# Reordering a block attention's turns and its opening, and the last expert layer's products

## The chip, the cores and the metric

The kernel runs on all eight cores of one Trainium2 chip. Each core has its own instruction streams for TensorE (PE; the loads of its stationary operand are listed as PEld), VectorE (DVE), ScalarE (ACT), GpSimd (POOL) and SyncE (SP, which issues transfers). Every stream is worked through in order; streams wait for each other on semaphores. The metric is the device time of the slowest core, in microseconds.

## The reference, cut to what matters

One hybrid layer on 1024 tokens of width 512: a convolution with block attention, an expert layer with low-rank experts, a grouped-query attention, and the expert layer again. Each step has a layer norm in front and a residual.

```python
# block attention: blocks of 128 tokens, 16 heads of 64
q, k, v = split(conv(layernorm(x)))                  # each [1024, 128]
qh, kh, vh = (t @ w + b for ...)                     # [1024, 16, 64]
scores = where(causal, qh * scale @ kh.T, -1e9)      # per block and head, 128 x 128
o = softmax(scores) @ vh
x = x + (einsum(o, wo) + bo) @ proj_w + proj_b
# expert layer: 64 experts of rank 16, the best 16 of them for each token
scores = xn @ Wr.T
G = softmax over the top 16 of scores, 0 elsewhere
x = x + 2 * einsum((xn @ A) * G, B)
```

## The kernel before

Each core has all tokens, with its own block of 128 first. It computes the block attention and the first expert layer for all tokens, and the last expert layer (`phase_own_tail`) for its own block alone.

**`phase_block_attention`** works on half the tokens (four blocks) and two heads at a time: a pair `w`, of which there are 16; pairs 0 to 7 belong to the first half. Head `n = 2w` or `2w + 1` counts one head over four blocks. The path of a pair goes over all engines:

- TensorE projects queries and keys (`project_q`, `project_k`, into the one bank `proj_ps`), VectorE evacuates them (`q_out`, `k_out`);
- TensorE computes scores (`score`), VectorE masks them and takes row maxima (`mask_scores`, four instructions a head), ScalarE takes exponentials and row sums (`exponent`, four a head), VectorE inverts the sums (`inverse`), GpSimd normalises (L527);
- TensorE turns the probabilities, that is, transposes them (`turn(n)`, into the one bank `a_T`), ScalarE copies them out (`turned_out(n)`); `turn(n)` waits for the copy of `n - 1`;
- TensorE mixes them with V (`mix(w)`, into the one bank `a_O`), ScalarE and VectorE split the result into a high and a low part (`mixed_out`, `mixed_lo`); `mix(w)` waits for `mixed_lo(w - 1)`;
- TensorE projects the result out and adds up over the eight pairs of a half (`project_out`).

The loop over `w` is a software pipeline: turn `w` of the loop holds the score of pair `w`, the turnings of heads `2w - 2` and `2w - 1`, the mixing of pair `w - 2`, `project_k(w + 2)`, `project_out(w - 3)` and `project_q(w + 3)`. Each engine has this order written out by hand. In turn 11 the first half's sum is complete; `projected_out(0)` (ScalarE) and `projected_lo(0)` (VectorE) split it, and four expansions (`expand`, back to width 512) follow, one a turn, from turn `EXPAND_AT` = 12 on; VectorE adds each to the residual and takes the row statistics of the next layer norm. Turns 16 to 18 empty the pipeline and begin that layer norm.

Ahead of the loop TensorE computes V in 16 units, with the first two query and key projections between them. The units use the three score banks and `a_O` in rotation, so the first score waits for units to be evacuated.

**`phase_own_tail`** routes the own block (top 16 of 64 by VectorE), multiplies by `A` in two halves of 512 columns (`up_ps`), scales by the gates (`hg`), turns each half (four transposes), and multiplies by `B` into two banks of 256 columns each, eight chunks a bank. Each bank is added to the residual and stored by its own transfer.

Of the kernel before, what the change touches and what calls it, by code (L numbers as in the profile page):

```python
# [5 lines left out]
F32 = mybir.dt.float32  # L6
# [3 lines left out]
ACT = mybir.ActivationFunctionType  # L10
AX_X = mybir.AxisListType.X

P = 128
# [429 lines left out]
def phase_block_attention(core, scope, qkvT, wa, d, ffn_raw_loaded, ffn_xT):  # L443
# [4 lines left out]
    nc, tiles = core.nc, core.tiles  # L448
# [3 lines left out]
    CH = 8  # L452
# [15 lines left out]
    yT_hi = sb("a_yT_hi", [P, HALF], F32R)  # L468
    yT_lo = sb("a_yT_lo", [P, HALF], F32R)
    mask = sb("a_mask", [P, P], F32)  # L470
    *S_ps, proj_ps = core.banks
    T_ps, O_ps = ps("a_T"), ps("a_O")
    acc_ps = [ps(f"a_acc{i}") for i in range(2)]
# [30 lines left out]
    ln = LayerNorm(core, scope, "a", 0, [acc_ps[0]], count=4, xT=ffn_xT,  # L504
                   xn=V[:, 0, :].rearrange("p (s d) -> p s d", s=2))

    EXPAND_AT = CH + 4
    expand_ps = lambda i: acc_ps[0] if i < 4 else core.banks[i % 4]

    core.clear_left()  # L510
    with nc.Block() as block:
# [18 lines left out]
        def _(pe):  # L530
# [11 lines left out]
                             (qkvT[0][:, 1, t], qkvT[1][:, 1, t]), True, True).then_inc(k_done, 1)  # L542

            def score(w):
                if w == 0:
                    pe.wait_ge(v_ready, 2 * tiles)
                else:
                    pe.wait_ge(masked, 2 * w - 1)
                pe.wait_ge(q_ready, w + 1)
                pe.wait_ge(k_ready, w + 1)  # L550
                for j in range(4):
                    t = slice(j * P, (j + 1) * P)
                    for head in range(2):
                        r = slice(64 * head, 64 * head + 64)
                        last = pe.matmul(S_ps[(2 * w + head) % BANKS][:, t], qT[r, w % SLOTS, t], kT[r, w % SLOTS, t],  # L555
                                         start=True, stop=True, skip_group_check=True)
                last.then_inc(scored, 1)
# [9 lines left out]

            def mix(w):
                pe.wait_ge(probT_ready, 2 * w + 2)
                if w >= 1:  # L570
                    pe.wait_ge(oT_lo_ready, w)
                for j in range(4):
                    t = slice(j * P, (j + 1) * P)
                    for head in range(2):
                        e = (2 * chunk_of(w) + head) * 64
                        last = pe.matmul(O_ps[64 * head:64 * head + 64, t], V[:, 4 * half_of(w) + j, e:e + 64],
                                         probT[:, (2 * w + head) % RING, t], start=True, stop=True,
                                         skip_group_check=True)
                last.then_inc(mixed, 1)
# [16 lines left out]
            for u in range(2 * tiles):  # L596
                i, c = u // 2, u % 2
                if u >= 4:
                    pe.wait_ge(v_ready, u - 3)
                cols = slice(c * HALF, (c + 1) * HALF)  # L600
                parts_matmul(pe, V_ps[u % 4][:, :], (qkvT[0][:, 2, i * P:(i + 1) * P], qkvT[1][:, 2, i * P:(i + 1) * P]),
                             (wa["qkv_hi"][:, 2, cols], wa["qkv_lo"][:, 2, cols]), True, True).then_inc(v_done, 1)
                if u % 4 == 3:
                    (project_q, project_k)[u // 4 % 2](u // 8)

            project_q(AHEAD)
            for w in range(PAIRS + 3):
                if w < PAIRS:
                    score(w)
                if 1 <= w <= PAIRS:  # L610
                    turn(2 * w - 2)
                if 2 <= w <= PAIRS + 1:
                    mix(w - 2)
                if w + AHEAD < PAIRS:
                    project_k(w + AHEAD)
                if 1 <= w <= PAIRS:
                    turn(2 * w - 1)
                if w >= 3:
                    project_out(w - 3)
                if EXPAND_AT <= w < EXPAND_AT + 4:  # L620
                    expand(w - EXPAND_AT)
                if w + AHEAD + 1 < PAIRS:
                    project_q(w + AHEAD + 1)
                if w == PAIRS:
                    pe.wait_ge(residual, 4)
                if w >= PAIRS:
                    ln.tensor_turn(pe, w - PAIRS)
# [5 lines left out]
        @block.scalar  # L633
        def _(act):
            def exponent(n):
                act.wait_ge(masked, n + 1)
                for j in range(4):
                    p = prob[:, n % RING, j * P:(j + 1) * P]
                    last = act.activation(p, p, ACT.Exp, bias=neg_max[:, n, j:j + 1], scale=-1.0,  # L639
                                          accum_out=row_sum[:, n, j:j + 1])  # L640
                last.then_inc(exp_ready, 1)

            def turned_out(n):
                act.wait_ge(prob_turned, n + 1)
                if n >= RING:
                    act.wait_ge(mixed, (n - RING) // 2 + 1)
                act.copy(probT[:, n % RING, :], T_ps[:, :]).then_inc(probT_ready, 1)  # L647

            def mixed_out(w):
                act.wait_ge(mixed, w + 1)  # L650
                if w >= 2:
                    act.wait_ge(projected, w - 1)
                act.copy(oT_hi[:, w % 2, :], O_ps[:, :]).then_inc(oT_hi_ready, 1)

            def projected_out(h):
                act.wait_ge(projected, CH * (h + 1))
                act.activation(yT_hi[:, :], acc_ps[h][:, :], ACT.Identity,
                               bias=core.bias_cols[:, 19:20]).then_inc(yT_hi_ready, 1)

            for w in range(PAIRS + 2):  # L660
                if 1 <= w <= PAIRS:
                    turned_out(2 * w - 2)
                if w < PAIRS:
                    exponent(2 * w)
                if w == PAIRS:
                    rows.scalar_std(act, range(0, 4), 4)
                if w < PAIRS:
                    exponent(2 * w + 1)
                if w >= 2:
                    mixed_out(w - 2)  # L670
                if 1 <= w <= PAIRS:
                    turned_out(2 * w - 1)
                if w == CH + 3:
                    projected_out(0)
                if w >= PAIRS:
                    ln.scalar_hi(act, w - PAIRS)
            projected_out(1)
            ln.scalar_hi(act, 2)
            ln.scalar_hi(act, 3)

        @block.vector
        def _(dve):
# [47 lines left out]
            for u in range(2 * tiles):  # L730
                i, c = u // 2, u % 2
                dve.wait_ge(v_done, u + 1)
                cols = slice(c * HALF, (c + 1) * HALF)
                dve.tensor_tensor(V[:, i, cols], V_ps[u % 4][:, :], bv_row[:, cols], ALU.add).then_inc(v_ready, 1)
                if u % 4 == 3:
                    (q_out, k_out)[u // 4 % 2](u // 8)
            q_out(AHEAD)
            dve.wait_ge(consts, 1)
            for w in range(PAIRS + 3):
                if w >= 3:  # L740
                    mixed_lo(w - 3)
                if w < PAIRS:
                    mask_scores(2 * w)
                if 1 <= w <= EXPAND_AT:
                    inverse(2 * w - 1)
                if w < PAIRS:
                    mask_scores(2 * w + 1)
                if w + AHEAD < PAIRS:
                    k_out(w + AHEAD)
                if w < PAIRS:  # L750
                    inverse(2 * w)
                if w + AHEAD + 1 < PAIRS:
                    q_out(w + AHEAD + 1)
                if w == CH + 3:
                    projected_lo(0)
                if EXPAND_AT < w <= EXPAND_AT + 4:
                    i = w - EXPAND_AT - 1
                    add_residual(i)
                    dve.wait_ge(residual, i + 1)
                    rows.vector_stats(dve, chain, range(i, i + 1))  # L760
                if EXPAND_AT <= w < PAIRS:
                    inverse(2 * w + 1)
                if w == PAIRS:
                    rows.vector_rstd(dve, chain, range(0, 4))
# [948 lines left out]
def phase_own_tail(core, scope, b, stored, out):  # L1713
# [32 lines left out]
    with nc.Block() as block:  # L1746
# [8 lines left out]
        def _(pe):  # L1755
# [16 lines left out]
            for k in range(dk):  # L1772
                last = pe.matmul(route_ps[:, 0:K], xT[:, k, :], wr[:, k, :], start=(k == 0), stop=(k == dk - 1))  # L1773
            last.then_inc(routed, 1)
            for half in range(2):
                for k in range(dk):
                    last = pe.matmul(up_ps[half][:, :], xT[:, k, :], a[:, k, half * HALF:(half + 1) * HALF],  # L1777
                                     start=(k == 0), stop=(k == dk - 1))
                last.then_inc(up_done, 1)
            for half in range(2):  # L1780
                pe.wait_ge(hg_ready, half + 1)
                turn(hgT_ps[half], hg[:, half * HALF:(half + 1) * HALF]).then_inc(hg_turned, 1)
            for bank, part in zip(down_banks, parts):
                for c in range(C):
                    pe.wait_ge(hgT_ready, c // 4 + 1)
                    last = pe.matmul(bank[:, part], hgT[:, c, :], bm[:, c, part], start=(c == 0), stop=(c == C - 1))  # L1786
                last.then_inc(down_done, 1)

        @block.scalar
        def _(act):  # L1790
# [149 lines left out]
```

## Time and profile before

| | |
|---|---|
| median of 3 runs | 420.24 us (420.18 to 420.74) |
| profiled execution | 420.75 us, span of its slowest core (5) 419.0 us |
| spans of the eight cores | 414.8 to 419.0 us |
| busy share of the span | TensorE 95%, VectorE 60%, ScalarE 46%, GpSimd 27% |
| block attention, from the trace | 73 to 194 us |
| last expert layer, products | 400 to 416 us |

The span runs from the first to the last instruction of a core; the 1.75 us around it are not in the trace. The busy time of TensorE overlaps: a matmul's record is longer than the distance to the next one, so distances between starts tell what the work costs.

### The profile page before, as it was taken

Reading aid. Unit: us, or ns where it says so; the run is one execution under the profiler, and the core shown is the slowest. Engines: PE = TensorE matmul, PEld = TensorE weight load, DVE = VectorE, ACT = ScalarE, POOL = GpSimd, SP = SyncE. Lnnn points to the kernel's source line nnn. Section 1 sums busy time; section 2 is a strip of 40 time slices with the busy share of each in tenths; the row PEclk is TensorE's granted clock in tenths of the full one; section 3 lists DMA queues with packets and bytes.
Section 4 is the critical chain, followed back from the end, with each engine's and each line's share of the span. In section 5 each row is a group of like instructions: output and inputs, shape, how many; then the busy total and the mean of one; then the engine's idle time right before and its main releaser. Section 6 shows DMA issues by size and latency. Waiting matters only on the chain. (4 is left out here: it accounts for less than half of the span.)

```text
span 419.0 us, 6440 instructions; the slowest of 8 cores (414.8 to 419.0 us)
## 1 busy us (share of the span) xinstructions
PE 397.2 (95%) x2276; PEld 286.1 (68%) x2276; DVE 253.4 (60%) x741; ACT 194.0 (46%) x525; POOL 113.1 (27%) x111
## 2 busy tenths in 40 slices
PE   8899999979999999978999999999999999999997
PEld 8788787856777766656777878787786543433555
DVE  3768401975776767777864454555495788991330
ACT  0711101037888887764522122233244377888420
POOL 0756500913333333313925300000071001110000
PEclk9999999998999999999999999999999989999999
DMA  7970000750000000002200000000030000000000
GB/s 198 299 231 6 0 0 2 221 195 2 2 0 2 2 0 2 2 0 69 82 2 0 2 2 0 2 0 0 2 125 1 2 0 2 1 2 0 2 0 25
DMA packets 9487, 15.52 MB, mean 37 GB/s; under 512 B 1120, under 2 KB 4960, under 8 KB 9456
## 3 DMA queue, kind: packets, MB, share of 16 engines
q1 hardware_dynamic: 9136, 14.56, 11.5%
q10 hardware_dynamic: 320, 0.56, 0.5%
q8 instruction: 18, 0.29, 0.3%
q14 instruction: 13, 0.11, 0.1%
HBM read 14.86 MB, written 0.26 MB: 36 GB/s over the span
## 5 line engine op out<-in xcount | busy, mean ns | idle before, releaser
L639 ACT ACTIVATE a_prob<-a_prob,a_neg_max 128x128 f32<-128x128 f32 x128 | 49.6, 389 | 18.1 <-DVE a_neg_max L704 18.1
L527 POOL TENSOR_TENSOR a_prob<-a_prob,a_row_inv 128x512 f32<-128x512 f32 x32 | 33.3, 1041 | 63.5 <-DVE a_row_inv L711 63.5
L1649 DVE TENSOR_REDUCE g_neg_part<-bank 128x1 f32<-128x512 f32 x64 | 41.9, 686 | 9.0 <-PE bank L1416 8.3
L1615 ACT ACTIVATE g_prob<-g_b 128x512 f32<-128x512 f32 x64 | 34.2, 600 | 7.0 <-PE g_b L1439 6.6
L704 DVE CUSTOM_DVE_ANT_0 a_prob<-bank,a_mask 128x128 f32<-128x128 f32 x128 | 28.8, 284 | 2.4 <-PE bank L555 2.4
L1024 ACT COPY f_h_sb<-f_up 128x512 f32<-128x512 f32 x16 | 9.4, 587 | 43.4 <-PE f_up L28 43.4
L398 PE MATMUL c_conv<-c_ln_xT_lo,conv_hi 128*128 128x512 f32 x72 | 29.1, 404 | 0.0
L398 PE MATMUL c_conv<-c_ln_xT_hi,conv_hi 128*128 128x512 f32 x72 | 28.6, 397 | 0.0
L1416 PE MATMUL bank<-g_k_op,g_q_op 64*128 64x512 f32 x64 | 26.6, 470 | 0.3 <-DVE g_neg_part L1649 0.3
L26 PE MATMUL bank<-f_b_hi,f_hg_lo 128*128 128x512 f32 x64 | 25.5, 399 | 0.5 <-DVE f_hg_lo L944 0.4
L647 ACT COPY a_probT<-a_T 128x512 f32<-128x512 f32 x32 | 18.6, 582 | 15.4 <-PE a_T L565 15.4
L27 PE MATMUL bank<-f_b_lo,f_hg_hi 128*128 128x512 f32 x64 | 25.3, 396 | 0.0
L28 PE MATMUL bank<-f_b_hi,f_hg_hi 128*128 128x512 f32 x64 | 25.3, 395 | 0.0
L1439 PE MATMUL g_b<-g_q_op,g_k_op 64*128 64x512 f32 x64 | 23.7, 458 | 0.6 <-ACT g_prob L1615 0.6
L639 ACT ACTIVATION_READ_ACCUMULATOR a_prob<-a_prob,a_neg_max 128x1 f32 x128 | 24.0, 188 | 0.0
L1343 POOL TENSOR_TENSOR g_q_op<-g_turned_max,g_own_head 8x512 fp32r<-8x512 f32 x7 | 7.2, 1035 | 59.4 <-ACT g_turned_max L1562 59.4
L944 DVE TENSOR_TENSOR f_hg_lo<-f_hg,f_hg_hi 128x512 fp32r<-128x512 f32 x16 | 12.2, 760 | 18.1 <-ACT f_hg_hi L1032 18.1
L398 PE MATMUL c_conv<-c_ln_xT_hi,conv_lo 128*128 128x512 f32 x72 | 22.8, 397 | 0.0
L565 PE MATMUL a_T<-ident,a_prob 128*128 128x128 f32 x128 | 21.3, 290 | 0.9 <-ACT a_probT L647 0.8
L1416 PEld LDWEIGHTS bank<-g_k_op,g_q_op 64*128 64x128 f32 x64 | 10.8, 187 | 15.3 <-issue 8.4
L688 DVE TENSOR_SCALAR a_qT<-bank,bias_cols 128x512 f32<-128x512 f32 x16 | 12.0, 751 | 15.2 <-PE bank L28 15.2
L107 DVE BATCH_NORM_STATS2 stats<-x 128x6 f32<-128x512 f32 x25 | 16.2, 686 | 8.1 <-DMA x<-in_x 7.8
(299 smaller groups left out, 961.3 us busy)
## 6 DMA issues: line engine op xcount, KB each, us to landing
raw<-in_conv_w SPq DMA_DIRECT2D x3, 768.0 KB, 13.0
raw<-in_AT SPq DMA_DIRECT2D x1, 2048.0 KB, 11.4
raw<-in_Bm SPq DMA_DIRECT2D x1, 2048.0 KB, 16.5
x<-in_x SPq DMA_DIRECT2D x6, 256.0 KB, 12.8
gqa_raw<-in_qwT SPq DMA_DIRECT2D x1, 1024.0 KB, 6.6
b_ow<-in_owT SPq DMA_DIRECT2D x1, 1024.0 KB, 6.0
x<-in_x ACTq DMA_DIRECT2D x2, 256.0 KB, 6.5
raw<-in_wq SPq DMA_DIRECT2D x1, 512.0 KB, 11.1
```

The source lines that it names most:

```text
L26: pe.matmul(out, stationary[1], moving[0], start=start, stop=False)
L27: pe.matmul(out, stationary[0], moving[1], start=False, stop=False)
L28: return pe.matmul(out, stationary[0], moving[0], start=False, stop=stop)
L398: last = pe.matmul(conv_ps[(h * M3 + m) % 4][:, :].rearrange("p (i t) -> p i t", t=P), (conv_hi, conv_lo)[a][:, s, k, w], x[b], start=(fir ...
L527: pool.tensor_tensor(p, p, bcast(row_inv[:, n, :], P), ALU.mult).then_inc(prob_ready, 1)
L565: last = pe.transpose(T_ps[:, t], prob[:, n % RING, t], core.ident[:, :])
L639: last = act.activation(p, p, ACT.Exp, bias=neg_max[:, n, j:j + 1], scale=-1.0, accum_out=row_sum[:, n, j:j + 1])
L704: last = dve.tensor_tensor_reduce(out=prob[:, n % RING, t], in0=S_ps[n % BANKS][:, t], in1=mask[:, :], scale=-1.0, scalar=3e38, op0=ALU.ad ...
L1416: pe.matmul(S_ps[m % RING][:, :], q_op[op_rows(g), j, g // 2, :], k_op[op_rows(g), g // 2, tokens(h)], start=True, stop=True).then_inc(sco ...
L1439: pe.matmul(E_ps[e % RING][:, :].rearrange("p (j t) -> p j t", t=P), k_op[op_rows(g), g // 2, u * P:(u + 1) * P], q_op[op_rows(g), :, g // ...
L1615: act.activation(prob[:, e % SLOTS, :], E_ps[e % RING][:, :], ACT.Exp, scale=SCALE).then_inc(exp_ready, 1)
L1649: dve.tensor_reduce(neg_part[:, n, j, h:h + 1], S_ps[m % RING][:, :], AX_X, ALU.max, negate=True)\
```

## The change

In the opening, the projections between the V units come one unit earlier each, `k_out(0)` and `k_out(1)` move from VectorE to ScalarE, an exponential of one column is put ahead of them so that its table is loaded, and the first two turns are written out in an order of their own, where `score(0)` waits for 14 evacuated V units, `score(1)` for 15 and `mix(0)` for all. In each later turn, `mix(w - 2)` goes ahead of `turn(2w - 2)` on TensorE, and `exponent(2w)` ahead of `turned_out(2w - 2)` on ScalarE. The expansions start a turn earlier (`EXPAND_AT` = 11); `projected_out(0)` goes from the end of turn 11 to its front, and `projected_lo(0)` and `add_residual` go ahead of `inverse(2w)`. The standard deviation of the next layer norm (with its table load) goes to the front of turn 16. In the tail, the first turning of `hg` goes between the products of `up` 1, and the products of `B` are cut into quarters, of which the first goes ahead of the second turning.

```diff
+    spare, spared = sb("a_spare", [P, 1], F32), core.sem("a_spared")
-    EXPAND_AT = CH + 4
+    EXPAND_AT, INVERSE_LATE = CH + 3, CH + 4
...
             def score(w):
-                if w == 0:
-                    pe.wait_ge(v_ready, 2 * tiles)
-                else:
+                if w < 2:
+                    pe.wait_ge(v_ready, 2 * tiles - 2 + w)
+                if w >= 1:
                     pe.wait_ge(masked, 2 * w - 1)
...
             def mix(w):
                 pe.wait_ge(probT_ready, 2 * w + 2)
-                if w >= 1:
+                if w == 0:
+                    pe.wait_ge(v_ready, 2 * tiles)
+                else:
                     pe.wait_ge(oT_lo_ready, w)
...
-                if u % 4 == 3:
-                    (project_q, project_k)[u // 4 % 2](u // 8)
-
-            project_q(AHEAD)
-            for w in range(PAIRS + 3):
+                if u % 3 == 0 and u:
+                    n = u // 3 - 1
+                    if n < 4:
+                        (project_q, project_k)[n % 2](n // 2)
+
+            score(0)
+            project_q(2)
+            score(1)
+            project_k(2)
+            project_q(3)
+            turn(0)
+            project_k(3)
+            turn(1)
+            project_q(4)
+            for w in range(2, PAIRS + 3):
                 if w < PAIRS:
                     score(w)
+                if 2 <= w <= PAIRS + 1:
+                    mix(w - 2)
                 if 1 <= w <= PAIRS:
                     turn(2 * w - 2)
-                if 2 <= w <= PAIRS + 1:
-                    mix(w - 2)
                 if w + AHEAD < PAIRS:
                     project_k(w + AHEAD)
...
+            act.activation(spare[:, 0:1], core.eps[:, 0:1], ACT.Exp).then_inc(spared, 1)
+            k_out(0)
+            k_out(1)
             for w in range(PAIRS + 2):
+                if w == PAIRS:
+                    rows.scalar_std(act, range(0, 4), 4)
+                if w == CH + 3:
+                    projected_out(0)
+                if w < PAIRS:
+                    exponent(2 * w)
                 if 1 <= w <= PAIRS:
                     turned_out(2 * w - 2)
-                if w < PAIRS:
-                    exponent(2 * w)
-                if w == PAIRS:
-                    rows.scalar_std(act, range(0, 4), 4)
                 if w < PAIRS:
                     exponent(2 * w + 1)
                 if w >= 2:
                     mixed_out(w - 2)
                 if 1 <= w <= PAIRS:
                     turned_out(2 * w - 1)
-                if w == CH + 3:
-                    projected_out(0)
...
-                if u % 4 == 3:
-                    (q_out, k_out)[u // 4 % 2](u // 8)
-            q_out(AHEAD)
+                if u in (3, 9):
+                    q_out(u // 6)
             dve.wait_ge(consts, 1)
-            for w in range(PAIRS + 3):
+            mask_scores(0)
+            q_out(2)
+            mask_scores(1)
+            inverse(0)
+            k_out(2)
+            mask_scores(2)
+            q_out(3)
+            inverse(1)
+            mask_scores(3)
+            k_out(3)
+            inverse(2)
+            q_out(4)
+            for w in range(2, PAIRS + 3):
...
+                if w == CH + 3:
+                    projected_lo(0)
+                if EXPAND_AT < w <= EXPAND_AT + 4:
+                    add_residual(w - EXPAND_AT - 1)
                 if w < PAIRS:
                     inverse(2 * w)
                 if w + AHEAD + 1 < PAIRS:
                     q_out(w + AHEAD + 1)
-                if w == CH + 3:
-                    projected_lo(0)
                 if EXPAND_AT < w <= EXPAND_AT + 4:
                     i = w - EXPAND_AT - 1
-                    add_residual(i)
                     dve.wait_ge(residual, i + 1)
                     rows.vector_stats(dve, chain, range(i, i + 1))
...
+            up(0, range(dk)).then_inc(up_done, 1)
+            up(1, range(2))
+            turn_hg(0)
+            up(1, range(2, dk)).then_inc(up_done, 1)
+            down(0, 0)
+            turn_hg(1)
+            down(1, 0)
+            down(0, 1).then_inc(down_done, 1)
+            down(1, 1).then_inc(down_done, 1)
```

The new `k_out` of ScalarE is an `ACT.Identity` with the bias column, from `proj_ps` into `kT`. `up(half, ks)` holds the products of the chunks `ks` of one half, `turn_hg(half)` waits for `hg` and turns it, `down(n, half)` waits for the copied half and multiplies its four chunks into bank `n`.

## Rows read from the trace of the kernel before

**Rows 1.** Waits of TensorE, 86 to 200 us: total, times, longest (us).

```profile
PE bank L26 <- DVE a_kT L694: 3.2, 4, 1.8
...
PE a_O L576 <- DVE a_oT_lo L715: 1.7, 2, 1.3
```

**Rows 2.** Timeline of TensorE in turn 8: start, us, instruction.

```profile
132.37 1.16 PE L555 MATMUL bank<-a_kT,a_qT 64*128 64x128 f32 x16
...
134.05 1.09 PE L576 MATMUL a_O<-a_probT,a_v 128*64 128x128 f32 x16
135.07 0.50 PE L26 MATMUL bank<-qkvT_hi,qkv_lo 128*128 128x512 f32 x1
...
135.93 0.66 PE L565 MATMUL a_T<-ident,a_prob 128*128 128x128 f32 x4
...
137.91 1.16 PE L555 MATMUL bank<-a_kT,a_qT 64*128 64x128 f32 x16
```

**Rows 3.** Timeline of VectorE, same turn: `q_out`, `mixed_lo`, first and fourth mask.

```profile
132.48 0.75 DVE L688 TENSOR_SCALAR a_qT<-bank,bias_cols 128x512 f32<-128x512 f32 x1 [1.10 <-PE bank L28]
133.15 0.68 DVE L715 TENSOR_TENSOR a_oT_lo<-a_O,a_oT_hi 128x512 fp32r<-128x512 f32 x1
133.74 0.28 DVE L704 CUSTOM_DVE_ANT_0 a_prob<-bank,a_mask 128x128 f32<-128x128 f32 x1
...
134.37 0.29 DVE L704 CUSTOM_DVE_ANT_0 a_prob<-bank,a_mask 128x128 f32<-128x128 f32 x1
```

**Rows 4.** Timeline of ScalarE, same turn: copy, first and fifth exponential.

```profile
134.16 0.59 ACT L647 COPY a_probT<-a_T 128x512 f32<-128x512 f32 x1 [0.85 <-PE a_T L565]
134.70 0.40 ACT L639 ACTIVATE a_prob<-a_prob,a_neg_max 128x128 f32<-128x128 f32 x1
...
136.26 0.39 ACT L639 ACTIVATE a_prob<-a_prob,a_neg_max 128x128 f32<-128x128 f32 x1
```

**Rows 5.** Timeline of GpSimd, same turn.

```profile
134.84 1.04 POOL L527 TENSOR_TENSOR a_prob<-a_prob,a_row_inv 128x512 f32<-128x512 f32 x1 [2.34 <-DVE a_row_inv L711]
```

**Rows 6.** Timeline of all engines near 180 us.

```profile
179.88 0.58 ACT L647 COPY a_probT<-a_T 128x512 f32<-128x512 f32 x1
...
180.61 0.63 PE L565 MATMUL a_T<-ident,a_prob 128*128 128x128 f32 x4 [0.75 <-ACT a_probT L647]
```

**Rows 7.** Timeline of TensorE, opening: last products ahead of `project_q(2)`, score 2.

```profile
86.38 0.39 PE L27 MATMUL bank<-qkvT_lo,qkv_hi 128*128 128x512 f32 x1
86.61 0.39 PE L28 MATMUL bank<-qkvT_hi,qkv_hi 128*128 128x512 f32 x1
...
99.11 1.16 PE L555 MATMUL bank<-a_kT,a_qT 64*128 64x128 f32 x16
```

**Rows 8.** Timeline of TensorE: scores 12 to 15.

```profile
154.52 1.16 PE L555 MATMUL bank<-a_kT,a_qT 64*128 64x128 f32 x16
...
162.20 1.16 PE L555 MATMUL bank<-a_kT,a_qT 64*128 64x128 f32 x16
...
168.32 1.16 PE L555 MATMUL bank<-a_kT,a_qT 64*128 64x128 f32 x16
...
174.05 1.16 PE L555 MATMUL bank<-a_kT,a_qT 64*128 64x128 f32 x16
```

**Rows 9.** Timeline of VectorE: one row's statistics.

```profile
167.35 0.70 DVE L107 BATCH_NORM_STATS2 stats<-x 128x6 f32<-128x512 f32 x1
```

**Rows 10.** Busy time by window: length, engines (instructions), granted clock, DMA.

```profile
94.00:95.00 1.00, 1.00 (x13) 0.78 (x9) 0.32 (x1) 0.23 (x2) 0.02 (x1) 0.52 0.00 0
...
166.00:190.00 24.00, 19.34 (x162) 13.55 (x160) 17.80 (x64) 17.55 (x59) 6.24 (x6) 1.00 0.00 1
```

**Rows 11.** Timeline of TensorE, tail: both turnings of `hg`.

```profile
407.32 0.60 PE L1758 MATMUL bank<-ident,t_hg 128*128 128x128 f32 x4
408.27 0.65 PE L1758 MATMUL bank<-ident,t_hg 128*128 128x128 f32 x4 [0.35 <-DVE t_hg L1833]
```

**Rows 12.** Timeline of VectorE, tail: first half of `hg`.

```profile
404.16 0.69 DVE L1833 TENSOR_TENSOR t_hg<-t_up,t_gate 128x512 f32<-128x512 f32 x1 [0.74 <-PE t_up L1777]
```

More of the change, by code:

```diff
@@ L641, in exponent, with k_out @@
                 last.then_inc(exp_ready, 1)
+            def k_out(w):
+                act.wait_ge(k_done, w + 1)
+                c = chunk_of(w)
+                act.activation(kT[:, w % SLOTS, :], proj_ps[:, :], ACT.Identity,
+                               bias=core.bias_cols[:, 11 + c:12 + c]).then_inc(k_ready, 1)
             def turned_out(n):
@@ L679, in _ @@
             ln.scalar_hi(act, 3)
+            act.wait_ge(spared, 1)
         @block.vector
@@ L743, in _ @@
                     mask_scores(2 * w)
-                if 1 <= w <= EXPAND_AT:
+                if 1 <= w <= INVERSE_LATE:
                     inverse(2 * w - 1)
@@ L753, in _ @@
                     q_out(w + AHEAD + 1)
-                if w == CH + 3:
-                    projected_lo(0)
                 if EXPAND_AT < w <= EXPAND_AT + 4:
                     i = w - EXPAND_AT - 1
-                    add_residual(i)
                     dve.wait_ge(residual, i + 1)
                     rows.vector_stats(dve, chain, range(i, i + 1))
-                if EXPAND_AT <= w < PAIRS:
+                if INVERSE_LATE <= w < PAIRS:
                     inverse(2 * w + 1)
@@ L1774, in _, with up, turn_hg, down @@
             last.then_inc(routed, 1)
-            for half in range(2):
-                for k in range(dk):
+            def up(half, ks):
+                for k in ks:
                     last = pe.matmul(up_ps[half][:, :], xT[:, k, :], a[:, k, half * HALF:(half + 1) * HALF],
                                      start=(k == 0), stop=(k == dk - 1))
-                last.then_inc(up_done, 1)
-            for half in range(2):
+                return last
+            def turn_hg(half):
                 pe.wait_ge(hg_ready, half + 1)
                 turn(hgT_ps[half], hg[:, half * HALF:(half + 1) * HALF]).then_inc(hg_turned, 1)
[L1783 to L1787, printed above, removed]
+            def down(n, half):
+                pe.wait_ge(hgT_ready, half + 1)
+                for c in range(4 * half, 4 * half + 4):
+                    last = pe.matmul(down_banks[n][:, parts[n]], hgT[:, c, :], bm[:, c, parts[n]],
+                                     start=(c == 0), stop=(c == C - 1))
+                return last
+            up(0, range(dk)).then_inc(up_done, 1)
[7 more added lines that the diff above has]
+            down(1, 1).then_inc(down_done, 1)
         @block.scalar
```

## The prediction, made before the changed kernel ran

> **What bounds the kernel now.** I read the page first: TensorE is busy nearly all the span, so its idle time and its order of work come next. The waits of TensorE over the block attention [rows 1] show little: four waits for a key projection's evacuation, 3.2 us with 1.8 the longest, in the opening, and two waits of the mixing for `oT_lo`, 1.7 us. The reader would conclude that a turn of the loop is a solid run of matmuls, 5.54 us from score to score [rows 2]. The timelines of the other engines over the same turn say more.
>
> VectorE's `q_out` starts only when `project_q`, the last work of TensorE's turn, is done, and the row says so [rows 3]. Behind it in VectorE's queue stand `mixed_lo` at 133.15 and the first head's masks, the fourth ending at 134.37 + 0.29 = 134.66. The inverse of the other head comes next, and releases GpSimd at 134.84, which ends at 135.88 [rows 5]; TensorE's second turning, of head 2w-1, starts at 135.93 [rows 2]. Behind that stand `project_out` and `project_q`, and then the ring starts again. So a turn is a closed ring: `project_q`, `q_out`, `mixed_lo`, masks, inverse, normalisation, second turning, `project_out`, `project_q`. From `mixed_lo` to the second turning it takes 135.93 - 133.15 = 2.78, and the remaining leg 5.54 - 2.78 = 2.76. TensorE's own work fills the same 5.54; the two are tied, and lengthening the ring lengthens the turn.
>
> ScalarE is not in that ring. It copies the first turning out at 134.16 and starts the first head's exponentials at 134.70, just as the masks allow [rows 4]: the copy goes in a hole where ScalarE waited 0.85 us for TensorE.
>
> **The turns.** Two orders change. On TensorE the mixing goes ahead of the first turning; on ScalarE the four exponentials of head 2w go ahead of the copy `turned_out(2w-2)`. The second price is the large one. There is one bank `a_T` for all turnings, so the second turning waits for the copy of the first (`probT_ready`, in `turn`). Today that copy is done long before it is needed. In the new order it is queued behind the exponentials, and those wait for the masks. Behind the copy on ScalarE stand the other exponentials, `mixed_out` and the second copy; behind the waiting turning on TensorE stand `project_out`, `project_q` and the next score, and VectorE's next `q_out` waits for these. So the ring gets a new middle:
>
> - `mixed_lo` start to the end of the fourth mask: 134.66 - 133.15 = 1.51 [rows 3];
> - to the first exponential 0.04, four exponentials 136.26 - 134.70 = 1.56, the copy 0.59 [rows 4];
> - from the copy's end to the turning: 0.15, as where TensorE really waited for this copy, 179.88 + 0.58 = 180.46 to 180.61 [rows 6]. The lower bound is the 0.05 between GpSimd's end and the turning [rows 2, 5]. I take the case of the same pair of engines.
>
> That is 1.51 + 0.04 + 1.56 + 0.59 + 0.15 = 3.85 instead of 2.78: 1.07 more per turn, 0.97 at the lower bound. The rest of the ring keeps its 2.76, so a turn takes 6.61.
>
> Moving the mixing has a price too, hidden under the first. It may start when `mixed_lo` ends, 133.15 + 0.68 = 133.83, instead of right behind the score. Then 1.02 of mixing [rows 2], a turning and a key projection follow, which puts TensorE at the second turning about 0.2 later than now, well inside the 1.07. How a mixing directly behind a score switches, no row shows: between nothing and the 0.2 that lies between them, also hidden.
>
> Turn 2 has no `mixed_lo` and no `project_out`; its masks start behind the score: 1.16 of score [rows 2], 134.66 - 133.74 = 0.92 of masks [rows 3], then 1.56 + 0.59 + 0.15 = 2.30 as above and two wakes of 0.04 bring the second turning 4.46 after the score's start, and the rest of the turn, the 1.98 from a second turning to the next score [rows 2] without the three products of `project_out`, takes 1.3: 5.8, near enough to 5.54 that I leave it out. The ring holds in turns 3 to 10: 8 x 1.07 = +8.6.
>
> **Late turns.** From score 11 to score 15 the kernel now takes 5.54, then 7.68 (154.52 to 162.20), 6.12 and 5.73 [rows 8], 25.07 in all. The long one holds the mixing's wait of 1.3 us [rows 1], because `projected_lo(0)` on VectorE waited for a ScalarE instruction at the end of its turn. The change removes that wait: `projected_out(0)` goes to the front of ScalarE's turn, where it lies in the new wait for the masks. The expansions come a turn earlier, three products of 86.61 - 86.38 = 0.23 each [rows 7], 0.7. So turns 11 and 12 take 6.61 + 0.7 = 7.3 each. Turn 13 has an expansion where `project_q` was, and in VectorE's queue the statistics of a row, 0.70 [rows 9], its aggregate and an inverse now stand ahead of `mixed_lo`, 0.9 in all: 7.5. Turn 14 has no `q_out`: 4.46 to the second turning, as in turn 2, and 137.91 - 135.93 = 1.98 to the next score [rows 2]: 6.4. The sum is 28.5, +3.4. From score 15 on, the square root's table load moves ahead of a copy, the residual is no longer late, but the turnings of the last heads each wait for a copy behind exponentials. Gain and loss are each about an engine's stall of 1 us; I take 0, bounds -1 and +1.
>
> **Opening.** The V products and the two first query and key projections are as many as before, so they end at 86.61 plus 0.23 [rows 7]. Then score 0 follows directly, since `score(0)` asks for 14 evacuated units, not 16, and ScalarE takes two of VectorE's evacuations (two of 0.7, hidden in ScalarE's idle time; the exponential table is loaded ahead of them). From 86.9: score 1.16, masks 0.92, and score 1 at 89.1; key projection done at 91.1; `k_out`, `project_q(3)`, done at 92.8; meanwhile the masks of head 2 end at 92.8, its exponentials take 1.56 and the copy `turned_out(0)` behind them 0.59, so turning 1 starts at 95.1, `project_q(4)` follows, and score 2 starts at 96.3 against 99.11 [rows 7]. That is -2.8. The old opening also lost clock: granted 0.52 from 94 to 95 [rows 10], at half rate for some 3 us, so up to 1.5 us of loss; if the new one loses it too the gain is only 1.3. I take -2.4, near the end where it is kept, as its waits are shorter.
>
> **Tail.** The second turning of `hg` waits 0.35 at 408.27, 0.95 behind the first at 407.32 [rows 11]. With half of `up` 1 behind the first turning and `down(0, 0)` behind that, both turnings start without waiting: `hg` half 0 is ready at 404.16 + 0.69 = 404.85 [rows 12]; the four `up` products of half 1 end at 407.32 and began before 404.16, so two of them take 1.6 or more, and the first turning comes at about 405.6. Two turnings of 0.5 replace 0.95 + 0.5: -0.45, less the switching between kinds of matmul, bounds 0 and -0.45. I take -0.4. The first store starts later, hidden under the second half's products. No other DMA moves.
>
> **Sum.** 8.6 + 3.4 + 0 - 2.4 - 0.4 = +9.2. The profiled execution took 420.75, so 430.0; the median of the runs is 0.5 below the profiled execution, so 429.4 us.
>
> **The clock.** In the new turn TensorE idles twice, waiting for `mixed_lo` and for the copy: 6.61 - 5.54 and what its own work no longer fills, about 1.2 of 6.61. The late turns of now idle as much, 24.00 - 19.34 = 4.66 of 24, at a granted clock of 1.00 [rows 10]: one of the two levels, 2.4 GHz, so I take full clock. The 0.52 in the opening, nearly the 1.2 GHz level, came after waits of up to 1.8 us [rows 1, 10].
> By the Trainium skill, "TensorE: Matmul & The Clock Gate", section "A second HAM failure mode: psum-queue depth-cycling", frequent short idles between groups of matmuls can make the clock swing between its levels. By that rule the new turns would lose clock where I take none, which is the first rival; the late turns [rows 10] do not agree with it.
>
> **Rivals.**
> - The clock falls in the turns. A low stretch as in the opening costs up to 1.5; one in every second turn from 3 to 14 is 6 x 1.5 = 9: 438. For it: the opening [rows 10]. Against it: the late turns at 1.00. Chance 0.06.
> - The copy is not in the ring: ScalarE's exponentials of head 2w are fed so early that the copy still ends before the second turning needs it. It decides once the masks end over 1.07 earlier than in the sum. Then the opening and the tail show, and the late wait goes: 420.24 - 2.4 - 0.4 = 417.4, faster. Against it: VectorE's queue has not changed ahead of the masks, `q_out` and `mixed_lo` still stand there. Chance 0.05.
> - The copy is early, and only the mixing's wait for `mixed_lo` is paid, 0.2 in some 12 turns: 417.4 + 2.4 = 419.8, no change. Chance 0.04.
> - The ring holds, but the opening and the end gain 3 to 5 us more than I see: 424 to 426. Chance 0.04.
>
> **How the numbers follow.** The forecast has the remaining 0.81. Its own bounds: a wake of 0.05 takes 0.1 x 12 = 1.2 off; the opening 0.4 either way and 1.1 up; the end 1 either way; a single low stretch of clock in the late turns 1.5 up. All downward ends give 426.8, upward ones 433; a little more on both sides, as not all ends meet: 426.5 to 433.5. That leaves out less than 2 in 10. Some 0.2% (0.8 us) is what a measurement tells from no change. Slower 0.91, from the forecast, the clock and the fourth rival; same 0.04; faster 0.05.
>
> **What would show it.** Score to score 6.6 in turns 3 to 10; TensorE idle about 0.9 before each second turning, put down to ScalarE's copy; ScalarE's exponentials waiting some 2 us per turn for the masks, its copies no longer for TensorE; score 2 near 96.5; no idle before the second turning in the tail. I would be wrong if second turnings still start on GpSimd's release, or if the granted clock in the turns leaves 1.00.

## The result and the profile after

The changed kernel is slower: 431.14 us median of three runs (430.53 to 431.58) against 420.21, a ratio of 1.026 with a 95% interval of 1.0235 to 1.0284. The forecast was 429.4, range 426.5 to 433.5. Runs in which cores of one die ran at a clearly lower clock than the others, here a fourth of 437.05 us, are left out of every time below but the 442.39 us of the first experiment.

The profiled execution took 431.58 us; its slowest core, core 4, spans 429.8 us, where core 5 of the kernel before spans 419.0. The table cuts both into stages, from the starts of TensorE's instructions (us). All lines of this section are core 4's.

| stage | before, core 5 | after, core 4 | difference | cores that kept full clock: before, after |
|---|---|---|---|---|
| start to first V product | 73.11 | 72.67 | -0.44 | |
| to score 2 | 26.00 | 23.56 | -2.44 | 25.0, 23.6 |
| score 2 to 3 | 5.58 | 5.69 | +0.11 | 5.66, 5.69 |
| scores 3 to 11 | 44.29 | 52.32 | +8.03 | the same on all cores |
| scores 11 to 15 | 25.07 | 28.25 | +3.18 | the same on all cores |
| score 15 to the last expansion's end | 20.18 | 24.10 | +3.92 | 20.15, 20.06 |
| to the first `up` of the tail | 206.17 | 205.24 | -0.93 | 205.0, 205 |
| to the last product | 15.44 | 14.87 | -0.57 | the same on all cores |

With 0.06 less behind the last product the differences make 10.8, which is 429.8 - 419.0. The -0.93 is not the change's work: core 5 of before had a stretch of lost clock at 344 to 347 us.

**The turns.** TensorE's waits from 86 to 206 us (total, times, longest), where the kernel before had two waits of the mixing [rows 1] and one of a turning for the copy, the 0.75 of [rows 6]:

```profile
PE a_T L568 <- ACT a_probT L668: 11.8, 15, 1.7
PE a_O L581 <- DVE a_oT_lo L740: 7.1, 12, 1.4
```

TensorE's timeline in turn 8 (start, us, instruction, idle before it and what ended it), to be laid beside [rows 2]:

```profile
134.63 1.16 PE L558 MATMUL bank<-a_kT,a_qT 64*128 64x128 f32 x16
136.23 1.09 PE L581 MATMUL a_O<-a_probT,a_v 128*64 128x128 f32 x16 [0.44 <-DVE a_oT_lo L740]
137.25 0.66 PE L568 MATMUL a_T<-ident,a_prob 128*128 128x128 f32 x4
...
139.23 0.63 PE L568 MATMUL a_T<-ident,a_prob 128*128 128x128 f32 x4 [0.62 <-ACT a_probT L668]
...
141.17 1.16 PE L558 MATMUL bank<-a_kT,a_qT 64*128 64x128 f32 x16
```

A turn is 141.17 - 134.63 = 6.54, and the second turning is now released by ScalarE's copy. On VectorE `mixed_lo` and the fourth mask, against [rows 3]:

```profile
135.40 0.68 DVE L740 TENSOR_TENSOR a_oT_lo<-a_O,a_oT_hi 128x512 fp32r<-128x512 f32 x1
...
136.63 0.29 DVE L729 CUSTOM_DVE_ANT_0 a_prob<-bank,a_mask 128x128 f32<-128x128 f32 x1
```

ScalarE's first exponential and its copy, against [rows 4], where the copy came first:

```profile
136.96 0.40 ACT L654 ACTIVATE a_prob<-a_prob,a_neg_max 128x128 f32<-128x128 f32 x1 [1.92 <-DVE a_neg_max L729]
...
138.52 0.56 ACT L668 COPY a_probT<-a_T 128x512 f32<-128x512 f32 x1
```

These rows are the ring: `mixed_lo` at 135.40, masks done at 136.63 + 0.29 = 136.92, exponentials from 136.96 to 138.52, copy done at 139.08, turning at 139.23. That is 3.83 from `mixed_lo` to the turning; from there to the next `mixed_lo` (141.94) it is 2.71. The first turning was done by 137.25 + 0.66 = 137.91, so the copy stood in ScalarE's queue for 138.52 - 137.91 = 0.61 with its operand there.

**Opening.** TensorE's last V product and score 2, against [rows 7]:

```profile
86.14 0.39 PE L28 MATMUL a_O<-qkv_hi,qkvT_hi 128*128 128x512 f32 x1
...
96.23 1.16 PE L558 MATMUL bank<-a_kT,a_qT 64*128 64x128 f32 x16
```

**Late turns.** TensorE's scores 12 to 15, against [rows 8], and its long waits from turn 13 on:

```profile
161.47 1.16 PE L558 MATMUL bank<-a_kT,a_qT 64*128 64x128 f32 x16
...
168.70 1.16 PE L558 MATMUL bank<-a_kT,a_qT 64*128 64x128 f32 x16
171.16 1.09 PE L581 MATMUL a_O<-a_probT,a_v 128*64 128x128 f32 x16 [1.30 <-DVE a_oT_lo L740]
...
176.11 1.16 PE L558 MATMUL bank<-a_kT,a_qT 64*128 64x128 f32 x16
...
180.54 0.63 PE L568 MATMUL a_T<-ident,a_prob 128*128 128x128 f32 x4 [1.66 <-ACT a_probT L668]
...
182.49 1.16 PE L558 MATMUL bank<-a_kT,a_qT 64*128 64x128 f32 x16
...
186.93 0.63 PE L568 MATMUL a_T<-ident,a_prob 128*128 128x128 f32 x4 [1.66 <-ACT a_probT L668]
...
189.68 1.98 PE L581 MATMUL a_O<-a_probT,a_v 128*64 128x128 f32 x16 [1.43 <-DVE a_oT_lo L740]
```

The mixing of 16 products that took 1.09 takes 1.98 after the last of these waits. Busy time by window says why (length; busy us and instructions of TensorE, its weight loads, VectorE, ScalarE, GpSimd; granted clock; DMA share, GB/s), four turns first, then the end of the attention:

```profile
121.55:147.71 26.16, 21.94 (x198) 16.67 (x197) 15.72 (x84) 18.49 (x77) 8.33 (x8) 1.00 0.01 2
...
188.00:200.00 12.00, 9.80 (x55) 7.61 (x54) 4.58 (x9) 5.70 (x11) 1.04 (x1) 0.57 0.00 0
```

In the four turns TensorE is idle 4.22 of 26.16 us, and the clock stays at 1.00 (it does on all eight cores). At the end it falls to the level of 1.2 GHz for some 10 us. That happened on cores 1, 3 and 4 (24.0 on average in that stage) and to a lesser extent on core 0 (21.33); cores 2, 5, 6 and 7 kept it and took 20.06. So about 9.1 of the loss (-1.4 + 8.03 + 3.18 - 0.1 - 0.57, cores that kept the clock in both kernels) is order of work, and up to 4 more is lost clock on the cores that end last.

**Tail.** TensorE's turnings of `hg`, against [rows 11]; neither waits:

```profile
417.03 0.60 PE L1795 MATMUL bank<-ident,t_hg 128*128 128x128 f32 x4
417.47 1.88 PE L1814 MATMUL t_up<-raw,t_xT 128*128 128x512 f32 x4
419.19 1.89 PE L1825 MATMUL t_down<-raw,t_hgT 128*128 128x256 f32 x8
420.92 0.60 PE L1795 MATMUL bank<-ident,t_hg 128*128 128x128 f32 x4
```

### The profile page after: what moved, and what is told of

It reads as the page before. It is cut to its first block and busy times, and to the rows that moved or that the text cites. A ratio compares the mean times of both kernels' runs of the same rounds, so it can differ in the third digit from the quotient of the medians.

```text
span 429.8 us, 6444 instructions; the slowest of 8 cores (424.8 to 429.8 us)
## 1 busy us (share of the span) xinstructions
PE 396.0 (92%) x2276; PEld 287.8 (67%) x2276; DVE 249.2 (58%) x739; ACT 195.1 (45%) x528; POOL 113.0 (26%) x111
## 5 line engine op out<-in xcount | busy, mean ns | idle before, releaser
L568 PEld LDWEIGHTS a_T<-ident,a_prob 128*128 128x128 f32 x128 | 14.1, 145 | 21.1 <-issue 20.2
L581 PE MATMUL a_O<-a_probT,a_v 128*64 128x128 f32 x256 | 19.3, 296 | 7.1 <-DVE a_oT_lo L740 7.1
L713 DVE TENSOR_SCALAR a_qT<-bank,bias_cols 128x512 f32<-128x512 f32 x16 | 12.0, 750 | 20.7 <-PE bank L28 20.7
L1476 PE MATMUL g_b<-g_q_op,g_k_op 64*128 64x512 f32 x64 | 23.3, 448 | 0.6 <-ACT g_prob L1652 0.6
L581 PEld LDWEIGHTS a_O<-a_probT,a_v 128*64 128x64 f32 x256 | 15.4, 147 | 10.0 <-issue 7.2
```

The lines of the kernel that those rows point to most:

```text
L568: last = pe.transpose(T_ps[:, t], prob[:, n % RING, t], core.ident[:, :])
```

## The experiments

Two theories stood against each other for the turns. Theory A, the prediction's: only the copy behind the exponentials closes a longer ring, and the mixing in front costs about 0.2. Theory B: each of the two orders closes a longer ring by itself. The first four experiments start from the changed kernel, the next three from the kernel before, and the last from the changed kernel again.

**ScalarE's old order back, the mixing still in front.**

```diff
+                if 2 <= w <= PAIRS:
+                    turned_out(2 * w - 2)
                 if w < PAIRS:
                     exponent(2 * w)
-                if 1 <= w <= PAIRS:
-                    turned_out(2 * w - 2)
+                if w == 1:
+                    turned_out(0)
```

> The changed kernel with ScalarE's old order in turns 2 to 16: the copy turned_out(2w-2) ahead of exponent(2w) again; the mixing stays in front on TensorE. Theory A, the prediction's: the copy behind the exponentials is what lengthens the ring, and the mixing in front alone costs only its wait for mixed_lo, 0.2 us a turn. Then turns 3 to 10 take about 5.7 instead of 6.54, and the time falls by some 12 x 0.8 to about 421 to 423 us. Theory B: either order alone closes a long ring. With the old ScalarE order the first turning stands behind the mixing, its copy ahead of the eight exponentials, and mixed_out behind these: mixed_lo 0.68, wake and mixing 1.15, turning 0.66, copy 0.5, eight exponentials 3.1, mixed_out 0.56 and some 0.1 of wakes are 6.75 a turn. Then the time stays at 430 to 435 us.

Measured: a ratio of 1.0464 (1.0392 to 1.0535), from two times only, 437.16 and 442.39 us; 6.76 a turn. Both times lie above the 430 to 435 of theory B; part of that is the end of the attention, 23.3 to 26.0 us from score 15 on cores 2 to 7. The turn, not the time, tells the theories apart. The lines are of core 4, whose granted clock in the turns (102 to 156 us) is 1.00. TensorE's turn:

```profile
129.16 1.16 PE L558 MATMUL bank<-a_kT,a_qT 64*128 64x128 f32 x16
131.49 1.09 PE L581 MATMUL a_O<-a_probT,a_v 128*64 128x128 f32 x16 [1.17 <-DVE a_oT_lo L742]
132.52 0.66 PE L568 MATMUL a_T<-ident,a_prob 128*128 128x128 f32 x4
...
135.88 1.16 PE L558 MATMUL bank<-a_kT,a_qT 64*128 64x128 f32 x16
```

ScalarE's copy and its `mixed_out` in the same turn:

```profile
133.21 0.59 ACT L668 COPY a_probT<-a_T 128x512 f32<-128x512 f32 x1 [2.11 <-PE a_T L568]
133.69 0.41 ACT L654 ACTIVATE a_prob<-a_prob,a_neg_max 128x128 f32<-128x128 f32 x1
...
136.78 0.56 ACT L674 CAST a_oT_hi<-a_O 128x512 fp32r<-128x512 f32 x1
```

VectorE's `mixed_lo`, first in this turn and then in the next, closes it:

```profile
130.66 0.69 DVE L742 TENSOR_TENSOR a_oT_lo<-a_O,a_oT_hi 128x512 fp32r<-128x512 f32 x1 [0.64 <-ACT a_oT_hi L674]
...
137.38 0.69 DVE L742 TENSOR_TENSOR a_oT_lo<-a_O,a_oT_hi 128x512 fp32r<-128x512 f32 x1 [0.64 <-ACT a_oT_hi L674]
```

The ring: `mixed_lo` 130.66, mixing 131.49, first turning 132.52, copy 133.21, eight exponentials from 133.69, `mixed_out` 136.78, next `mixed_lo` 137.38; 6.72 in this turn. Theory B holds. The mixing in front ties the first turning to `mixed_lo`, and in this order of ScalarE's queue all eight exponentials and `mixed_out` stand behind that turning's copy.

**TensorE's old order back, the copy still behind the exponentials.**

```diff
-                if 2 <= w <= PAIRS + 1:
-                    mix(w - 2)
                 if 1 <= w <= PAIRS:
                     turn(2 * w - 2)
+                if 2 <= w <= PAIRS + 1:
+                    mix(w - 2)
```

> The changed kernel with TensorE's old order in the turns: turn(2w-2) ahead of mix(w-2) again; on ScalarE the exponentials of head 2w stay ahead of the copy. Theories A and B: the ring through the copy (masks, four exponentials, copy, second turning) is untouched, so turns 3 to 10 keep 6.5 us, TensorE's wait ahead of the second turning grows by what it no longer waits ahead of the mixing, and the time stays at 429 to 433 us. Theory C, the mixing in front is the whole cause: turns near 5.54 and a time near 419 us.

Measured: 1.0205 (1.017 to 1.024), 6.54 a turn, as with both new orders. Waits of TensorE on core 7, 86 to 206 us:

```profile
PE a_T L568 <- ACT a_probT L668: 16.0, 16, 1.7
...
PE a_O L581 <- DVE a_oT_lo L740: 0.7, 1, 0.7
```

The mixing's waits are all but gone and the turning's have grown by 4.2; the turn's length has not moved. In the full change the ring through the copy sets the turn, and what the mixing waits is taken from what the turning would wait. The kernel's time, 428.94 us, is some 2 us below the full change's, though the intervals just overlap: from score 15 to the end of the attention the four cores that kept the clock take 19.5 us, the four others 20.4 to 21.8.

**Both old orders back**, the opening, the late turns and the tail staying new (both edits above).

> The changed kernel with both old orders in the turns; the new opening, the new late part and the new tail stay. If the turns' two orders carry the loss and the rest of the change is a gain, turns 3 to 10 take 5.54 again, score 2 comes 1.4 to 2.4 earlier after the first V product than before, the tail's products take 14.87 instead of 15.44, and the time is 416.5 to 419 us, below both kernels. Rival: the late part is itself a loss, because projected_out(0) ahead of the exponentials of turn 11 now delays them with no wait to hide in; then turns 11 to 14 take over 25.1 and the time is 419 to 421.

Measured: 0.9937 (0.991 to 0.9964), 5.54 a turn: faster than before. So the two orders cost 2.6 + 0.6 = 3.2%, and the rest of the change gains 0.6%. Five cores lost clock after one wait; on TensorE's timeline of core 0:

```profile
178.95 0.86 PE L568 MATMUL a_T<-ident,a_prob 128*128 128x128 f32 x4 [2.50 <-ACT a_probT L668]
179.74 1.98 PE L581 MATMUL a_O<-a_probT,a_v 128*64 128x128 f32 x16
```

Those five took 20.95 from score 15 to the end, the three others 19.85.

**The changed kernel, with matmuls of the identity into a free bank in its three long late waits** (nothing reads them; `keep_running(n)`, which both kernels already use elsewhere, issues n of 128 columns).

```diff
+                if w == PAIRS:
+                    keep_running(pe, core, proj_ps, 5)
                 if 2 <= w <= PAIRS + 1:
                     mix(w - 2)
...
+                if w in (PAIRS - 2, PAIRS - 1):
+                    keep_running(pe, core, proj_ps, 6)
                 if 1 <= w <= PAIRS:
                     turn(2 * w - 1)
```

> The changed kernel with matmuls of no use put into TensorE's long waits of the last turns: six (about 0.24 each) ahead of the second turning in turns 14 and 15, where it waits 1.66, and five ahead of mix(14), where it waits 1.43. Theory D: the clock of the slowest cores falls at 188 us because of these waits, and costs them up to 4 us between score 15 and the end of the attention (24.0 on cores 1, 3 and 4 against 20.06 on the cores that keep their clock). Then all cores take about 20.1 there and the time is 427 to 428 us. Rival: the clock falls for another reason; then some cores still take 23 to 24 there and the time stays at 431.

Measured: 430.13 and 430.96 us, too few for an interval. Core 4 at the end of the attention:

```profile
188.00:200.00 12.00, 9.85 (x79) 7.59 (x79) 6.79 (x14) 8.58 (x20) 1.80 (x2) 1.00 0.00 1
```

The clock that read 0.57 in this window reads 1.00, and the last stage takes 20.06 to 20.10 on all eight cores. That the 4 us of this stage came from the clock, and the clock from these waits, is shown in the profiled execution. A gain in the time is not: 427 to 428 was expected, and 430.96 lies within the changed kernel's own 430.53 to 431.58. Another core then ended last: seven cores span 425.4 to 426.6, but core 5 lost clock in the grouped-query attention, which this change doesn't touch, and spans 428.3. The only wait of TensorE there from 338 to 352 us is a short one:

```profile
351.58 0.78 PE L1480 MATMUL g_b<-g_q_op,g_k_op 64*128 64x512 f32 x1 [0.58 <-ACT g_prob L1656]
...
354.00:358.00 4.00, 4.00 (x19) 1.19 (x16) 2.12 (x7) 2.10 (x5) 0.45 (x1) 0.50 0.02 4
```

**The kernel before with the new opening alone.**

```diff
-                if u % 4 == 3:
-                    (project_q, project_k)[u // 4 % 2](u // 8)
-            project_q(AHEAD)
-            for w in range(PAIRS + 3):
+                if u % 3 == 0 and u:
...
+            score(0)
+            project_q(2)
+            score(1)
...
+            for w in range(2, PAIRS + 3):
```

> The kernel before with the new opening alone. From the runs so far: score 2 starts 23.6 after the first V product on every core, where it was 25.0 on cores that kept the clock and 26.0 to 26.6 on those that lost it, and turn 2 takes 5.4 instead of 5.7. If these gains add to the rest unchanged, the time falls by 1.7 to 3 us, to 417.5 to 418.8. Rival: the gain is given back, because the earlier loop loses its clock later on; then 420.

Measured: 0.9953 (0.9934 to 0.9971), 418.2 us. Score 2 comes 23.58 after the first V product, on all cores, where before took 25.0 on four cores and 26.0 to 26.6 on the four that lost clock.

**The kernel before with the new tail alone** (`phase_own_tail` as in the change).

> The kernel before with the new tail alone. The products of the last expert layer take 14.87 us instead of 15.44, and nothing else moves: the time falls by 0.57, to about 419.7. Rival: the first store, which now starts later, meets the second one and holds back the end; then less than 0.3.

Measured: 0.9988 (0.9976 to 1.0), 419.66 us; the tail takes 14.87 instead of 15.44, on every core. The stage is sure, the kernel's time not.

**The kernel before with the new late turns alone** (early expansions, `projected_out(0)`, `projected_lo(0)`, `add_residual` and the standard deviation moved ahead).

```diff
-    EXPAND_AT = CH + 4
+    EXPAND_AT, INVERSE_LATE = CH + 3, CH + 4
...
+                if w == PAIRS:
+                    rows.scalar_std(act, range(0, 4), 4)
+                if w == CH + 3:
+                    projected_out(0)
```

> The kernel before with the late part alone (expansions a turn earlier, projected_out(0) and the standard deviation at the front of their turns, the evacuations ahead of the inverse). From the kernel with both old orders: scores 11 to 15 take 25.02 instead of 25.07, and from score 15 to the end 19.85 instead of 20.15 where the clock holds, 20.95 where it falls. So the time is within 0.7 us of before. Rival: the early expansions are a gain of their own that the other parts hid; then 1 us or more below.

Measured: 1.0019 (1.0007 to 1.0032), 420.82 us. The mixing's wait of 1.3 [rows 1] is gone, yet scores 11 to 15 take 25.02 instead of 25.07: with the expansions a turn earlier, four of them fall in these turns instead of three, and TensorE is busy 23.45 of 25.10 us, where it was 22.55 of 25.15. One wait stands out on TensorE's timeline of core 0, in the last turns, where that work is now missing:

```profile
180.62 1.08 PE L565 MATMUL a_T<-ident,a_prob 128*128 128x128 f32 x4 [2.49 <-ACT a_probT L647]
```

In the kernel before, the same 2.5 us between `project_out` and this turning (178.1 to 180.61) held an expansion, and were two waits of 0.81 and 0.75. Seven cores lost clock there and took 20.7 to 22.2 from score 15 to the end; the eighth kept it and took 19.83, 0.3 better than before.

**A version that gathers this up**: both old orders, and nine of the same matmuls in the one long wait (each stands as two instructions in the trace).

```diff
+                if w == PAIRS:
+                    keep_running(pe, core, proj_ps, 9)
                 if 1 <= w <= PAIRS:
                     turn(2 * w - 2)
```

> The kernel with both old orders in the turns, and nine matmuls of no use (about 0.24 each) in TensorE's wait of 2.50 us ahead of the first turning of turn 16, after which five of eight cores lost clock in the profile. If the wait is why, all cores take 19.85 from score 15 to the end of the attention instead of 20.95 on five of them, and the time is about 1 us below that kernel's 417.4, near 416.4. Rival: the clock of the slowest core falls somewhere else, and the time stays at 417.4.

Measured: 0.9922 (0.9906 to 0.9938), 416.53 us median of six runs (416.12 to 417.81). On core 0 the wait that was 2.50 is now 2.17 of matmuls and 0.49 of idle:

```profile
176.19 2.17 PE L36 MATMUL bank<-ident 128*128 128x128 f32 x18
178.85 0.63 PE L568 MATMUL a_T<-ident,a_prob 128*128 128x128 f32 x4 [0.49 <-ACT a_probT L670]
```

All cores take 19.83 from score 15 to the end, and every core's mean clock is 0.999 or 1.000. It is faster than both kernels. Against the version without the filling (0.9937) the intervals overlap, so that last step is shown in the stage and not in the time.

## Why the prediction was right, and where it was not

- **The ring of the turns: right.** `mixed_lo`, masks, exponentials, copy, second turning took 3.83 where 3.85 was worked out, the rest 2.71 instead of 2.76; 6.54 a turn instead of 6.61, so 8 x 1.00 = +8.0 instead of 8 x 1.07 = +8.6. (The length was right and the split of TensorE's idle time was not: 0.62 before the second turning instead of 0.9.) The wake of 0.15 from ScalarE to TensorE [rows 6] was the right one to take: 139.08 to 139.23.
- **The late turns: right** at +3.2 against +3.4, turn by turn 7.23, 7.23, 7.41, 6.38 against 7.3, 7.3, 7.5, 6.4.
- **The price of the mixing in front: wrong.** "About 0.2" a turn, and in the third rival 0.2 in some twelve turns for the mixing alone (419.8), missed a ring: `mixed_lo`, mixing, first turning, copy, eight exponentials, `mixed_out`, `mixed_lo`. Alone it makes the turn 6.76, so +1.2. It did not touch the forecast: with the copy behind the first four exponentials only four are left between it and `mixed_out`, which then starts at 140.54 in turn 8 and would let `mixed_lo` start some 0.6 later, ahead of the 141.94 that the other ring sets. Hidden under that ring the mixing cost 0.42, not 0.2: TensorE was ready for the second turning 139.23 - 0.62 - 134.63 = 3.98 behind the score, where it had taken 135.93 - 132.37 = 3.56 [rows 2]. The prediction had followed TensorE's queue behind the mixing and not ScalarE's behind the first turning's copy.
- **From score 15 to the end, "0, bounds -1 and +1", with one low stretch of 1.5: mis-sized.** On cores that kept the clock it was -0.1. On the cores that set the time it was +3.9: three waits of 1.4 to 1.7 followed one another and the clock stayed at its low level from about 189 to 199 us. The prediction saw waits of that length only in the old opening [rows 1, 10], and did not work out how long the last turnings would wait. Its first rival looked for the loss in turns 3 to 14, where there was none.
- **Opening: right for the slowest core**, -2.4, and the clock is kept, as was taken. On cores that had kept it before too the gain is 1.4.
- **Tail: right in kind, mis-sized**: -0.57, just outside its bound of -0.45. Neither turning waits, but the sum gave each 0.5 and took off for switching; the next product follows 0.44 and 0.43 behind their starts, 0.87 where the old pair took 1.44 (0.95 [rows 11] and 0.49 to the first product of `down`).
- **The stall of the late turns**: its removal was not priced by itself. Alone the new late turns are worth nothing (1.0019): one expansion more falls in them, and the hole that it leaves four turns behind the old stall, 2.5 us, costs seven cores their clock.

The total met the range with errors that cancel in part: +3.9 for the clock at the end against -0.6, -0.2 and -0.2 for turns, late turns and tail, and -0.4 and -0.9 of spread at the start and in the middle, makes 1.6, the difference between the 430.0 of the sum and the 431.58 of the profiled execution. That they cancel so far is luck. That the time lies in the range is less so: with the clock kept at the end, seven cores span 425.4 to 426.6, which with the 1.8 outside the span is about 427 to 428.

## What to carry to other kernels

When two queues are reordered at once, close the ring for each reordering by itself as well as for both: follow the moved instruction, then everything behind it on each engine it releases, until you are back at its start; here each alone cost 1.0 to 1.2 a turn, and together no more than one. A copy out of a bank that the next product needs belongs ahead of work that waits for something else; behind it, it cost 1.00 a turn here. And where work is moved out of a loop's last turns, look at what TensorE has left there: a wait of 2.5 us that costs nothing by itself can cost the clock of what follows.

## What the runs showed of the hardware

The granted clock behaved otherwise in the turns than behind them. With TensorE idle 4.22 of 26.16 us in pieces of 0.44 and 0.62 it stayed at 1.00 on all eight cores, and with ScalarE's old order alone, where one wait of 1.17 stands in each turn, at 1.00 on core 4; after waits of 1.66, 1.66 and 1.43, or one of 2.5, it fell to the lower level on some cores and not on others that ran the same instructions: four of eight in the changed kernel, five of eight with both old orders, seven of eight with the late turns alone. Matmuls whose output nobody reads, put into those waits, kept it on all eight, in both kernels that had them. Each of these counts is from one profiled execution. The length of the wait alone does not decide: in the grouped-query attention core 5 of the filled kernel lost its clock (0.50 from 354 to 358 us) behind a wait of 0.58, and core 5 of the kernel before (0.56 from 344 to 347 us) behind one of 0.57.
By the Trainium skill, "TensorE: Matmul & The Clock Gate", section "A second HAM failure mode: psum-queue depth-cycling", frequent short idles between groups of matmuls made the clock swing in one kernel. The turns, with two short idles each, do not agree with it: 1.00 throughout.

What sets which core loses its clock after the same waits, no run here shows.
